# Softplus of a selective scan: the maximum taken from PSUM, and the residual added by TensorE

**Profile.** The page is one execution under the profiler, slowest core; times in us unless marked ns, Lnnn a source line. Parts: engine busy times, 40 slices in busy tenths (PEclk is TensorE's granted clock), DMA queues, the critical chain, the costliest instruction groups (busy, mean ns, idle before and its releaser), DMA issues.

```text
span 1063.7 us, 11662 instructions
## 1 busy us (share of the span) xinstructions
PE 755.4 (71%) x2602; PEld 343.0 (32%) x2602; DVE 967.3 (91%) x942; ACT 668.3 (63%) x1045; POOL 860.4 (81%) x400
## 2 busy tenths in 40 slices
PE   3767867857777786667777777776867768776664
PEld 1333422424233242333323333242423424233231
DVE  5499899999999989998999989999899998999996
ACT  3556866566675667647765586656767476764661
POOL 2188897888888789878987889778897888988885
PEclk9788888888688698987988788879897978888885
DMA  2788869699697987989788897989969798697981
GB/s 61 175 203 216 214 165 238 179 228 220 157 234 192 216 193 184 218 202 221 199 193 196 219 221 187 200 205 209 214 164 230 189 224 192 170 231 196 233 206 42
DMA packets 82225, 208.40 MB, mean 196 GB/s; under 512 B 9088, under 2 KB 34592, under 8 KB 82208
## 3 DMA queue, kind: packets, MB, share of 16 engines
q1 hardware_dynamic: 82208, 208.22, 81.5%
HBM read 176.74 MB, written 14.68 MB: 180 GB/s over the span
## 4 chain that ended last, share of the span: by engine, by line
issue 49%; POOL 28%; DVE 7%; PE 7%; ACT 4%; DMA 2%; POOLq 1%; SPq 1%; DVEq 0%; ACTq 0%
POOL ch L463 22%; POOL h L453 5%; DVE h L771 4%; PE work L907 3%; DMA d_rep<-delta_rows 2%; ACT decay L513 2%; DVE h L749 1%; PE work L911 1%; ACT L554 1%; POOLq L24 1%; ACT u_hi L592 1%; PE work L921 1%; POOL delta L445 1%; PE y L876 1%; POOL small L440 1%
## 5 line engine op out<-in xcount | busy, mean ns | idle before, releaser
L463 POOL TENSOR_TENSOR ch<-h,C_rep 128x1024 f32<-128x1024 f32 x256 | 625.7, 2452 | 150.8 <-DVE h L771 149.2
L771 DVE TENSOR_TENSOR_SCAN h<-decay,h 128x512 f32<-128x512 f32 x512 | 612.3, 1235 | 39.9 <-ACT decay L513 36.2
L513 ACT ACTIVATE decay<-d_rep,neg_A 128x512 f32<-128x512 f32 x512 | 347.4, 689 | 296.1 <-DVE h L771 261.6
L866 PE MATMUL u_rep<-u_stack,spread 128*128 128x512 f32 x384 | 171.3, 532 | 185.0 <-DVE h L749 177.0
L749 DVE TENSOR_TENSOR h<-u_rep,B_rep 128x1024 f32<-128x1024 f32 x192 | 230.9, 1203 | 13.7 <-PE u_rep L866 13.1
L453 POOL TENSOR_TENSOR h<-u_sb,B_rep 128x1024 f32<-128x1024 f32 x64 | 157.4, 2460 | 35.1 <-DMA u_sb<-u_rows 35.1
L866 PEld LDWEIGHTS u_rep<-u_stack,spread 128*128 128x128 f32 x384 | 72.4, 218 | 307.3 <-DVE h L749 266.9
L876 PE MATMUL y<-ch,gather 128*32 128x512 f32 x1024 | 149.4, 710 | 8.0 <-POOL ch L463 8.0
L921 PE MATMUL work<-h_hi,w 128*128 128x512 f32 x256 | 116.3, 454 | 0.4 <-ACT pos L530 0.4
L921 PE MATMUL work<-h_lo,w 128*128 128x512 f32 x256 | 106.9, 418 | 0.0
L907 PE MATMUL work<-xnT,w_C 128*128 128x512 f32 x64 | 52.3, 965 | 49.1 <-DVE x_res L781 26.1
(11 more groups left out here) (91 smaller groups left out, 658.2 us busy)
## 6 DMA issues: line engine op xcount, KB each, us to landing
d_rep<-delta_rows SPq DMA_DIRECT2D x256, 512.0 KB, 5.8
u_sb<-u_rows SPq DMA_DIRECT2D x64, 512.0 KB, 6.9
delta_rows<-delta SPq DMA_DIRECT2D x16, 512.0 KB, 3.1
u_stack<-u_hi SPq DMA_DIRECT2D x32, 256.0 KB, 5.9
u_stack<-u_lo SPq DMA_DIRECT2D x32, 256.0 KB, 4.3
x_in<-in_x SPq DMA_DIRECT2D x8, 512.0 KB, 5.4
x_res<-in_x SPq DMA_DIRECT2D x8, 512.0 KB, 5.7
out<-x_res SPq DMA_DIRECT2D x16, 256.0 KB, 2.4
```

The source lines that it names most:

```text
L463: pool.tensor_tensor(ch[:, s % NCG, :], h[:, s % NH, :], C_rep[s // GROUPS][:], ALU.mult)\
L513: act.activation(decay[:, k, :], d_rep[:, s % ND, steps(s, k)[1]], ACT.Exp, scale=neg_A[:, s // GROUPS, g:g + 1])\
L771: dve.tensor_tensor_scan(into, a, into, initial, ALU.mult, ALU.add).then_inc(scanned[k], 1)
L866: last = pe.matmul(u_rep[:, cols(half)], sel, stack[d][:, t, cols(half)], start=True, stop=True)
```

**Starting point.**

| | before |
|---|---|
| time, median of 3 runs | 1066.33 us (1060.88 to 1066.38) |
| profiled execution, own time | 1065.53 us |
| its span in the profile | 1063.7 us |
| VectorE busy (DVE) | 967.3 us, 91% |
| GpSimd busy (POOL) | 860.4 us, 81% |
| TensorE matmul busy (PE) | 755.4 us, 71% |
| ScalarE busy (ACT) | 668.3 us, 63% |
| DMA, 16 engines | 81.5% of their span |

**Task.**

```python
xn = _layernorm(x, axis=-1)

# _selective_scan(xn, x_proj_w, dt_proj_w, dt_proj_b, A_log, D): D_INNER 128, D_STATE 16, DT_RANK 32
A = -jnp.exp(A_log)
dbc = jnp.einsum('bld,nd->bln', x, x_proj_w)
delta, Bm, Cm = jnp.split(dbc, [DT_RANK, DT_RANK + D_STATE], axis=-1)
delta = jax.nn.softplus(jnp.einsum('blr,dr->bld', delta, dt_proj_w) + dt_proj_b)
deltaA = jnp.exp(delta[..., None] * A)
BX = delta[..., None] * Bm[:, :, None, :] * x[..., None]
# hs[t] = deltaA[t] * hs[t-1] + BX[t]
y = jnp.einsum('blds,bls->bld', hs, Cm) + Dp * x

# s = scan(xn) + reversed scan of reversed xn, with weights of its own
# g = silu(s2 * W2 relu(2 * s1 * W1 relu(2 * s0 * W0 [xn, -xn])))
out = x + s * g
```

**Change tried.** The logarithm becomes a background step ("log", two halves for each phase) that ScalarE writes into a `work` bank with no matmul; it stands one or two units later than before, and the third and fourth net1 steps of the second half move up. The maximum is taken by VectorE half by half from that bank, with `small` as its other operand and its output; GpSimd's last sum reads `small` and writes `delta`. At the store, TensorE adds x into the bank by a matmul with the identity ahead of the turned gate, and ScalarE copies the sum out to `x_res`; VectorE's residual add is gone, and the store is one unit later.

```diff
@@ -78,19 +78,21 @@
         (0, (9, 9, 9, 10), "net1", 2, 0), (0, (10, 10, 10, 10), "net1", 3, 0), (0, (11, 11, 12, 12), "net2", 0, 0),
         (0, (13, 14), "net0", 1, 1), (0, (14, 15), "net0", 0, 1), (0, (15, 16), "net0", 2, 1), (0, (16, 17), "net0", 3, 1),
         (1, (17,), "turn", 0, 0), (1, (18,), "turn", 0, 1), (1, (18,), "delta", 0, 0), (1, (19,), "delta", 0, 1),
-        (0, (20, 20, 20, 20), "net1", 0, 1), (0, (21, 21, 21, 21), "net1", 1, 1), (0, (22, 22, 22, 22), "net1", 2, 1),
-        (0, (23, 23, 23, 23), "net1", 3, 1), (0, (24, 24, 25, 25), "net2", 0, 1), (1, (27,), "B", 0, 0),
+        (0, (20, 20, 20, 20), "net1", 0, 1), (0, (21, 21, 21, 21), "net1", 1, 1), (0, (21, 21, 22, 22), "net1", 2, 1),
+        (0, (22, 22, 22, 22), "net1", 3, 1), (1, (23,), "log", 0, 0), (1, (23,), "log", 0, 1),
+        (0, (24, 24, 25, 25), "net2", 0, 1), (1, (27,), "B", 0, 0),
         (1, (27,), "B", 0, 1), (1, (28,), "C", 0, 0), (1, (28,), "C", 0, 1), (1, (28, 29), "net0", 0, 0),
         (1, (29, 30), "net0", 1, 0), (1, (30, 31), "net0", 2, 0), (1, (31, U), "net0", 3, 0),
         (1, (U + 1,), "delta", 1, 0), (1, (U + 2,), "delta", 1, 1), (1, (U + 3, U + 3, U + 3, U + 4), "net1", 0, 0),
         (1, (U + 4,), "B", 1, 0), (1, (U + 5,), "B", 1, 1), (1, (U + 5, U + 5, U + 5, U + 5), "net1", 1, 0),
-        (0, (U + 6,), "store", 0, 0), (0, (U + 6,), "store", 0, 1), (1, (U + 8,), "C", 1, 0), (1, (U + 8,), "C", 1, 1)]
+        (1, (U + 6,), "log", 1, 0), (1, (U + 6,), "log", 1, 1), (0, (U + 7,), "store", 0, 0),
+        (0, (U + 7,), "store", 0, 1), (1, (U + 8,), "C", 1, 0), (1, (U + 8,), "C", 1, 1)]
 
     AT = dict(
         u_1=9, statistics=9, high_u_1=10, low_u_1=11, aggregate=10, rough_rstd=11,
-        inverse=12, normalise=(15, 16), exp_0=20, small_0=21, log_0=21,
+        inverse=12, normalise=(15, 16), exp_0=20, small_0=21, constants=21,
         log1p_0=23, softplus_0=24, u_0=26, high_u_0=28, low_u_0=28, silu=26,
-        exp_1=U + 4, small_1=U + 5, log_1=U + 5, log1p_1=U + 6,
+        exp_1=U + 4, small_1=U + 5,
         softplus_1=U + 7, skip_term=U + 6, gate_y=U + 3)
 
     start = [(1, tuple(min(u, UNITS - 2) for u in units) if step == "net0" else units, step, arg, half)
@@ -256,8 +257,9 @@
                 return h1_lo_ready, FM * (HALVES * b + half) + ORDER[half].index(arg) + 1
             if step == "net1":
                 return h2_ready, FM * (HALVES * b + half) + arg + 1
-            if step in ("delta", "B", "C"):
-                return {"delta": z_taken, "B": B_ready, "C": C_ready}[step], HALVES * (2 * b + arg) + half + 1
+            if step in ("delta", "B", "C", "log"):
+                return {"delta": z_taken, "B": B_ready, "C": C_ready, "log": log1p_ready}[step], \
+                    HALVES * (2 * b + arg) + half + 1
             return {"turn": xnT_ready, "net2": net_out, "store": out_ready}[step], HALVES * b + half + 1
 
         class Section:
@@ -290,6 +292,15 @@
         opening = Section(start, SETUP)
         looped = Section(body, SETUP + len(start), len(body))
         closing = Section(end, SETUP + len(start) + (NB - 1) * len(body))
+
+        def bank_free(eng, sec, i, p):
+
+            if p >= 2:
+                after(eng, *taken(i, *sec.steps[p - 2]))
+            elif sec is opening:
+                after(eng, setup_taken[(SETUP + p) % 2], 1 + p)
+            else:
+                after(eng, *taken(i - 1, *body[p - 2]))
 
         block = ctx.enter_context(nc.Block())
 
@@ -391,7 +402,7 @@
                         store_u(i + 1, 0)
                     if s == AT["low_u_0"] + 1 and following:
                         stack_u(i + 1, 0)
-                    if s == UNITS + 7 and now:
+                    if s == UNITS + 8 and now:
                         store(i)
 
             units(-1, now=False)
@@ -441,8 +452,10 @@
 
             def softplus(b, d):
 
-                after(pool, log1p_ready, 2 * b + d + 1)
-                pool.tensor_tensor(delta[:], delta[:], pos[:], ALU.add).then_inc(delta_ready, 1)
+                after(pool, log1p_ready, HALVES * (2 * b + d + 1))
+                after(pool, u_ready, 2 * b + d)
+                after(pool, delta_stored, 16 * (2 * b + d))
+                pool.tensor_tensor(delta[:], small[:], pos[:], ALU.add).then_inc(delta_ready, 1)
 
             def input_term(b, s):
 
@@ -542,6 +555,10 @@
                 elif step == "net2":
 
                     act.copy(gate[:, cols(half)], src[:]).then_inc(net_out, 1)
+                elif step == "store":
+
+                    act.copy(x_res[:, half * TH:(half + 1) * TH, :], src[:].rearrange("p (j d) -> p j d", d=D))\
+                        .then_inc(out_ready, 1)
 
             def high_h1(b, arg, half, bank):
 
@@ -576,14 +593,13 @@
                 after(act, z_taken, HALVES * (phase + 1))
                 act.activation(ez[:], ez[:], ACT.Exp, scale=-1.0).then_inc(e_ready, 1)
                 after(act, e_ready, phase + 1)
-                after(act, log1p_ready, phase)
+                after(act, delta_ready, phase)
                 act.activation(small[:], ez[:], ACT.Identity, scale=-0.5, bias=1.0).then_inc(slope_ready, 1)
 
-            def log_of(b, d):
-
-                after(act, u_ready, 2 * b + d)
-                after(act, delta_stored, 16 * (2 * b + d))
-                act.activation(delta[:], ez[:], ACT.Ln, bias=1.0).then_inc(ln_ready, 1)
+            def log_half(phase, half, bank):
+
+                after(act, e_ready, phase + 1)
+                act.activation(work[bank][:], ez[:, cols(half)], ACT.Ln, bias=1.0).then_inc(work_full[bank], 1)
 
             def high_u(phase):
 
@@ -601,7 +617,10 @@
                     for p, b, step, arg, half, bank, use in sec.results(s, i):
                         if p in first_parts:
                             high_h1(*first_parts.pop(p))
-                        if step != "store":
+                        if step == "log":
+                            bank_free(act, sec, i, p)
+                            log_half(2 * b + arg, half, bank)
+                        else:
                             evacuate(b, step, arg, half, bank, use)
                     for part in first_parts.values():
                         high_h1(*part)
@@ -616,16 +635,12 @@
                             normalise(i + 1, half)
                     if s == AT["exp_0"] and following:
                         exp_of(2 * (i + 1))
-                    if s == AT["log_0"] and following:
-                        log_of(i + 1, 0)
-                        if not now:
-                            finish_constants()
+                    if s == AT["constants"] and not now:
+                        finish_constants()
                     if s == AT["high_u_0"] and following:
                         high_u(2 * (i + 1))
                     if s == AT["exp_1"] and following:
                         exp_of(2 * (i + 1) + 1)
-                    if s == AT["log_1"] and following:
-                        log_of(i + 1, 1)
                     if s == AT["high_u_1"] and now:
                         high_u(2 * i + 1)
 
@@ -718,16 +733,17 @@
 
                 dve.wait_ge(slope_ready, 1)
                 dve.tensor_tensor(small[:], small[:], ez[:], ALU.mult).then_inc(small_ready, 1)
-                log1p(0, 0)
-                dve.wait_ge(log1p_ready, 1)
-                dve.tensor_tensor(delta[:], delta[:], pos[:], ALU.add).then_inc(delta_ready, 1)
-
-            def log1p(b, d):
-
-                after(dve, ln_ready, 2 * b + d + 1)
-                after(dve, small_ready, 2 * b + d + 1)
-                dve.scalar_tensor_tensor(out=delta[:], in0=delta[:], scalar=-LOG_SLACK, in1=small[:],
-                                         op0=ALU.add, op1=ALU.max).then_inc(log1p_ready, 1)
+
+            def last_of_first_softplus():
+                dve.wait_ge(log1p_ready, HALVES)
+                dve.tensor_tensor(delta[:], small[:], pos[:], ALU.add).then_inc(delta_ready, 1)
+
+            def log1p(phase, half, bank, use):
+
+                after(dve, small_ready, phase + 1)
+                after(dve, work_full[bank], use + 1)
+                dve.scalar_tensor_tensor(out=small[:, cols(half)], in0=work[bank][:], scalar=-LOG_SLACK,
+                                         in1=small[:, cols(half)], op0=ALU.add, op1=ALU.max).then_inc(log1p_ready, 1)
 
             def delta_times_x(b, d):
                 after(dve, delta_ready, 2 * b + d + 1)
@@ -774,13 +790,6 @@
                 after(dve, summed, UNITS // QUADS * (b + 1))
                 after(dve, gate_ready, b + 1)
                 dve.tensor_tensor(gate[:], y[:], gate[:], ALU.mult).then_inc(gated_ready, 1)
-
-            def add_residual(b, half, bank, use):
-                after(dve, work_full[bank], use + 1)
-                after(dve, moved, 16 * (1 + HALVES) * b + 16)
-                dve.tensor_tensor(x_res[:, half * TH:(half + 1) * TH, :],
```

(39 more changed lines are left out.)

**Estimate beforehand.** The prediction took VectorE to bound the kernel where the change acts: 31 us gained there, less 6 us of stall behind TensorE's added matmuls, makes 25 us and a forecast of 1041 us, range 1029 to 1060.

**Outcome.** Run time went down by 0.75%.

The changed kernel takes 1057.33 us (median of 15 runs, 1054.6 to 1060.58) against 1066.24 us before (median of 15): ratio 0.9925, 95% interval 0.9915 to 0.9936, so 0.75% faster, a gain of 8 to 9 us. The profiled execution spans 1056.7 us against 1063.7 us.

A forecast was written before the change was run, and what follows sets the result against it.

The forecast's parts named there:

- What VectorE was to gain: Maximum and residual adds on VectorE: 20.8 us from two PSUM-operand halves, 10.3 us from adds leaving, together 31 us.
- The reason given: At the old maximum, VectorE and GpSimd keep each other waiting; GpSimd's two products take 5.68 us instead of 2.4.
- the price of TensorE's matmuls ahead of u_rep: At the store, one more matmul per half (about 0.97 us) behind VectorE's bank: 0.8 us VectorE stall per batch, 6 in all.
- The wait of the maximum for its operands: Before the maximum: the logarithm, moved up a unit, should leave time for two half logarithms of about 0.67 us each.
- VectorE as the bound: Where the change acts, VectorE is busy 121.61 of 129.0 us per batch; work taken off shortens it almost one for one.
- The other side: VectorE waits out half logarithms (2.7 us) and added matmuls (1.9 us) per batch, 37 us against 31: 1072 us; slower given 0.07.

The follow-up runs named there:

- the log in PSUM alone: Changed kernel with the residual part undone: store of transposes alone, VectorE adds x from PSUM, step order kept; 1049.8 us, ratio 0.9873 to the kernel before.
- the residual matmuls alone: Kernel before, with only TensorE adding x by the identity matmul and ScalarE copying the sum out, store in its old place; 1058.96 us, ratio 0.9956.

**Why the prediction held in its direction and failed in its size.**

- **The main cause of the measured outcome.** The forecast was 1041 us, 25 us less than before; measured were 1057.3 us, 8 to 9 us less. The change took 32 us of work off VectorE and gave about 25 us back as VectorE idle time, most of it at one place in each batch: the input product that waits for u_rep behind the store. VectorE's waits for u_rep rose from 13.1 to 30.5 us. With only the store's two steps put ahead of the log, one unit earlier, they fell to 12.6 us, and the kernel took 1040.1 us (ratio to the kernel before 0.9782) instead of 1057.3 (0.9925).

- **What VectorE was to gain** was put at 31 us: 20.8 for the maximum with one operand in PSUM, 10.3 for the residual add. VectorE's busy time fell by 32.3 us, and half a maximum measured 681 ns where 678 was forecast. This step was right. The reason given, that GpSimd and a VectorE operation with two SBUF operands keep each other waiting, fits: the old maximum took 2704 ns in the median, but 1226 the one time that it ran with GpSimd idle, in the opening; an operation of the same size with one operand in PSUM took 1203. The Trainium skill, "SBUF — State Buffer", section "SBUF: two separate sides", says that whichever of such a VectorE operation and a GpSimd operation starts first holds a shared pair of ports for its whole length, and the other waits; this trace agrees (in one batch GpSimd's product ends at 452.47 us, and the maximum that began beside it 1.1 us later).

- **The step that failed** was the price of TensorE's matmuls ahead of u_rep: an estimate of 0.8 us of stall in a batch, 6 us in all. The place was named rightly, behind a bank that VectorE releases; the 0.8 us was given without a working. At the store the trace after has seven such stalls, 1.5 us in four batches and 3.0, 4.5 and 3.2 in the others, 16.7 us. The estimate counted the added matmul and left out what stands in the same queue: the store may start only when half the maximum is done, because the log and the store share two banks in strict turn; then come two residual matmuls, eight turns of the gate and u_rep itself, 4.3 us at full clock (192.34 to 196.61 us), while VectorE has the second half of the maximum and two scans to do, about 3 us. The turns had become longer too: as matmuls that add to the bank they are two records each in the trace, as transposes they were one (19.8 us in all against 9.2). It takes both parts to make the wait: VectorE's waits for u_rep were 15.6 us with the log in PSUM alone and the same order, 12.7 us with the residual matmuls alone in the old place, 13.1 us before.

- **TensorE's clock** made it worse, which the estimate did not have. In the three batches with stalls of 3.0 us and more TensorE had waited 3.8 us for the maximum, and its first half store ran at a granted clock of about half (1.2 of 2.4 GHz); in the four with 1.5 us it had waited 2.4 to 2.6 us, and the same work ran at full clock. The same first half store as two stretches of the changed kernel (length, then busy us by engine; the third column from the end is the clock, 0.53 and 1.00):

```profile
443.50:446.80 3.30, 3.30 (x10) 2.27 (x11) 2.77 (x3) 0.00 (x0) 2.93 (x2) 0.53 0.40 89
...
570.26:572.10 1.84, 1.84 (x10) 1.36 (x11) 1.84 (x3) 0.00 (x0) 1.47 (x2) 1.00 0.96 216
```

  The Trainium skill, "TensorE: Matmul & The Clock Gate", Part 1, says that the clock gate sets the array's rate by how busy it has lately been, at full or half speed; both speeds are seen in the two stretches. The length of the wait does not settle it alone, as the last section shows.

- **The wait of the maximum for its operands** was taken as none ("it should leave time"). The logarithm was indeed in time (1.0 us of waiting in all), but the maximum's idle time rose from 6.0 to 13.4 us: 12.4 us of it for GpSimd's product `small`, which stayed where it was. This is the second term that was missed; the log part alone shows it as well, with 11.1 us. The 16.7 us at the store and the 7.4 us more at the maximum are nearly all of the 25.3 us that VectorE gave back.

- **VectorE as the bound** was right (the 129.0 us read as one batch are more than the 127.4 us of an average one, which changes no term): the same change with its store moved is 23.7 us below the kernel before (1040.13 against 1063.84), with GpSimd's work as it was. It did not pay one for one, though: the residual add alone took 10.7 us off VectorE's busy time and 4.9 us off the kernel; the rest is idle time in small pieces, whose cause was not looked into. The two parts alone give 14.0 and 4.9 us; together 8 to 9 us, with the wait that only both make.

- **The other side**, all of both half logarithms and both added matmuls waited out, 1072 us, did not come. Its second half, both added matmuls in every batch (1.9 us, about 15 us in all), was near the 16.7 us that the store cost, though that came from the whole stretch ahead of u_rep and not from these two matmuls.

What stays open: the 2.7 us in each batch that the second maximum waits for the log when the store stands ahead were not tried further.

**What to carry to other kernels.**

Work moved off a busy engine is worth its busy time only if the engine that takes it over, and the buffers it goes through, do not stand ahead of the busy engine's next input. Where steps share buffers in strict turn, list for each new step who must release its buffer and which operation stands behind it in the same engine's queue, and price that whole stretch, not the added instruction. A change of the order of two steps can then be worth more than the change itself: here about 15 us against 8.

**What the runs showed of the hardware.**

The same first half of the store, one residual half and its turns, took from 443.50 to 446.84 us at a granted clock of 0.54, and in another batch from 570.26 to 572.11 us at 1.00: 3.3 us against 1.9. Of seven such stores the three that came after a wait of TensorE of 3.8 us ran at 0.50 to 0.54, the four after 2.4 to 2.6 us at 1.00. So a wait for another engine was at times paid for a second time in TensorE's clock.

The length of that wait does not settle the clock alone. With the log in PSUM alone, the store's turns ran at half speed after a wait of 2.38 us:

```profile
444.90:446.50 1.60, 1.60 (x8) 1.60 (x9) 1.60 (x2) 0.00 (x0) 1.45 (x1) 0.50 0.67 151
```

In another batch of the same run they ran at full speed after 2.32 us (193.02 to 194.20 us, clock 1.00). What else tells the two apart, no run here shows.
